# Routed rows transposed by DMA instead of by TensorE, expert 0 loaded early, copies moved, in a sandwich layer on eight cores

## What was changed

Routed rows are transposed by DMA from xr, by the SyncE queue, up to two blocks ahead, into xTb or xT by turns (xTb lies where xb1 was, which is free by then); TensorE's transposes and ScalarE's copies of the routed blocks go. In block 15 the weights of expert 0 are loaded by plain DMAs as the slabs come free; once wix is known the indirect loads of the first routed block follow, and by the altered index table they move nothing where that block's expert is 0. The x1 rows of the last stage get a semaphore of their own, which ScalarE waits for ahead of the residual, and VectorE no longer waits for them. The copies of the shared second half: the four down slabs move into the attention stage, at three copies a block; five gate/up slabs are no longer copied but loaded as f32; the other six stay behind routed blocks 1 and 2, and those behind blocks 5 and 6 go.

```diff
@@ -124,6 +124,8 @@
 
     ohl = [sb(f"ohl{i}", 4 * 128, F16, xnT_at + 1024 * i)[0] for i in range(4)]
     ohh = [sb(f"ohh{i}", 4 * 256, F16, xb_at[1] + 2048 * i)[0] for i in range(4)]
+
+    xTb, _ = sb("xTb", HC * TB, BF16, xb_at[1])
     iot, _ = sb("iot", 256, BF16, slot0)
     lst, _ = sb("lst", 256, F16, slot0 + 512)
     sel, _ = sb("sel", 2 * 2 * NR, F16, slot0 + 1024)
@@ -215,7 +217,9 @@
         d_wdb, d_shb = sem("d_wdb"), sem("d_shb")
         d_ys = [sem(f"d_ys{i}") for i in range(3)]
         d_fl = [sem(f"d_fl{i}") for i in range(2)]
+        d_fx = [sem(f"d_fx{i}") for i in range(2)]
         d_xtl = sem("d_xtl")
+        d_xtt = [sem(f"d_xtt{i}") for i in range(2)]
         d_out = [sem(f"d_out{i}") for i in range(2)]
 
 
@@ -229,14 +233,13 @@
         def dn_bank(n):
             return ps[DN[n % 2] if n < 8 * S0 else DN4[(n - 8 * S0) % 4]]
 
-        def xt_at(k):
-
-
-            return 4 if k == NG + 1 else 1
-
         def w_loads(B):
 
-            return 1 if B < R0 else (B - R0 + 2 if B < S0 else NR + 2)
+
+            return 1 if B < R0 else (B - R0 + 3 if B < S0 else NR + 3)
+
+        def xt_of(B):
+            return xTb if R0 <= B < S0 and (B - R0) % 2 == 0 else xT
 
         block = En(nc.Block(no_gpsimd_drain=True))
 
@@ -303,8 +306,10 @@
                 elif n >= NF * S0 + 2:
                     t.wait_ge(v_act, n - 3)
                 if i == 0:
-                    if B < S0:
+                    if B < R0:
                         t.wait_ge(a_xt, 4 * (B + 1))
+                    elif B < S0:
+                        t.wait_ge(d_xtt[B % 2], 32 * ((B - R0) // 2 + 1))
                     else:
                         t.wait_ge(d_xtl, 16 * (B - S0 + 1))
                 bank = gu_bank(n)
@@ -312,7 +317,7 @@
                     for hc in range(HC):
                         m = t.matmul(bank[:, part * 256:(part + 1) * 256],
                                      wgu[i][:, hc * 256 + part * 128: hc * 256 + part * 128 + 128],
-                                     xT[:, hc * 256:(hc + 1) * 256],
+                                     xt_of(B)[:, hc * 256:(hc + 1) * 256],
                                      start=(hc == 0), stop=(hc == HC - 1))
                 m.then_inc(p_gu, 1)
 
@@ -344,10 +349,7 @@
 
                 k = j + 1
                 tt, half = divmod(b, 2)
-                if j < R0:
-                    t.wait_ge(v_xn2, 2 * j + tt + 1)
-                else:
-                    t.wait_ge(d_xr[j % 2], 32 * ((j - R0) // 2 + 1))
+                t.wait_ge(v_xn2, 2 * j + tt + 1)
                 if b == 0:
                     t.wait_ge(a_xt, 4 * j)
                     t.wait_ge(a_pt, 8 * min(k + 1, NG))
@@ -355,7 +357,7 @@
                     t.wait_ge(a_exp, 8 * min(k + 1, NG))
                     t.wait_ge(v_lg, max(0, min(k - 1, NG)))
                     t.wait_ge(v_rk, max(0, min(k - 1, NG)))
-                if b == 3 and j >= NG - 1:
+                if b == 3 and j == NG - 1:
                     t.wait_ge(a_xt, 4 * j + 2)
                 bank = xbk(j)[b]
                 for h in range(8):
@@ -432,8 +434,8 @@
                     if B >= 0:
                         gate_up(B, i)
                 for i in range(8):
-                    if 0 <= i - xt_at(k) < 4 and 1 <= k <= S0:
-                        block_transposes(k - 1, i - xt_at(k))
+                    if 1 <= i < 5 and 1 <= k <= NG:
+                        block_transposes(k - 1, i - 1)
                     if i in (5, 6) and k + 1 < NG:
                         attn_transposes(k + 1, i - 5)
                     if i == 6 and 1 <= k <= NG:
@@ -511,6 +513,7 @@
             def residual(g, tt):
                 n = 2 * g + tt
                 s.wait_ge(v_ln4, n + 1)
+                s.wait_ge(d_fx[tt], 16 * (g + 1))
                 s.activation(fr1[tt][:, :], fx1[tt][:, :], AF.Identity,
                              bias=ln3[:, 6 + tt: 7 + tt]).then_inc(a_res, 1)
 
@@ -534,8 +537,8 @@
                         silu_part(B, NF - 1)
                     if i == 6 and B >= S0:
                         residual(B - S0, 0)
-                    if 0 <= i - xt_at(k) < 4 and 1 <= k <= S0:
-                        block_evict(k - 1, i - xt_at(k))
+                    if 1 <= i < 5 and 1 <= k <= NG:
+                        block_evict(k - 1, i - 1)
                     if i in (5, 6) and k + 1 < NG:
                         attn_evict(k + 1, i - 5)
                     if i >= 1 and 0 <= B < S0:
@@ -840,7 +843,9 @@
                 settle()
                 mark(v.tensor_reduce(tb(3), A3, axis=AX.X, op=ALU.add))
                 settle()
-                mark(v.memset(tbe[:, 4 * 40: 4 * 40 + 1], 0.0))
+
+                mark(v.tensor_scalar(tbe[:, 4 * 40: 4 * 40 + 1], tbe[:, 3 * 40: 3 * 40 + 1], 0.0,
+                                     None, op0=ALU.is_equal))
                 mark(v.tensor_tensor(tbe[:, 4 * 40 + 1: 4 * 40 + NR], tbe[:, 3 * 40 + 1: 3 * 40 + NR],
                                      tbe[:, 3 * 40: 3 * 40 + NR - 1], op=ALU.is_equal))
                 mark(v.tensor_tensor(A3, blk(3), apx(cst, C_JB, [[0, NR], [1, NE]]),
@@ -925,7 +930,7 @@
                 n = 2 * g + tt
                 if q == 0:
                     if c == 0:
-                        v.wait_ge(d_fl[tt], 32 * (g + 1))
+                        v.wait_ge(d_fl[tt], 16 * (g + 1))
                     v.wait_ge((d_fra, d_frb)[c][tt], 16 * (g + 1))
                     settle()
                 a = slice(q * 512, (q + 1) * 512)
@@ -1094,7 +1099,10 @@
                                 sdn_in[512 + o: 512 + o + 128, :]).then_inc(d_shb, 16)
 
             def load_second(i):
-                if i < NF:
+                if i < 5:
+                    g.dma_start(wgu[i][:, :],
+                                sgu_in[(NF + i) * 128:(NF + i + 1) * 128, :]).then_inc(d_w[i], 16)
+                elif i < NF:
                     g.dma_start(wgu[i][:, :], sgu_d[i * 128:(i + 1) * 128, :]).then_inc(d_w[i], 16)
                 else:
                     o = (i - NF) * 128
@@ -1106,6 +1114,14 @@
                     g.wait_ge(p_gu, NF * B + i + 1)
                 else:
                     g.wait_ge(p_dn, 8 * B + 4 + i - NF + 1)
+
+            def load_zero(i):
+
+                if i < NF:
+                    g.dma_start(wgu[i][:, :], wgu_in[i * 128:(i + 1) * 128, :]).then_inc(d_w[i], 16)
+                else:
+                    o = (i - NF) * 128
+                    g.dma_start(wdn[i - NF][:, :], wdn_d[o: o + 128, :]).then_inc(d_w[i], 16)
 
             def load_routed(j, i):
                 r = j - R0
@@ -1121,7 +1137,8 @@
 
             def fetch_rows(j):
                 r = j - R0
-                g.wait_ge(p_xt, 4 * (j - 1))
+                if r >= 2:
+                    g.wait_ge(d_xtt[j % 2], 32 * (r // 2))
                 for tt in range(2):
                     g.indirect_dma_start(
                         xr[j % 2][:, tt * D:(tt + 1) * D], None, xn2_d[:, :],
@@ -1152,27 +1169,38 @@
                 load_x(k + 2)
                 if k >= 2:
 
-                    for n in range((k - 2) * 32 // 12, (k - 1) * 32 // 12):
-                        cast_down(n)
+                    for n in range(3 * (k - 2), 3 * (k - 1)):
+                        if n < 4 * NE:
+                            cast_down(n)
+                        else:
+                            cast_shared(NF + n - 4 * NE)
+            for i in range(15):
+                if i == 8:
+                    g.wait_ge(v_tix, 1)
+                    g.wait_ge(p_xt, 4 * NG)
+                    for p in range(2):
+                        g.wait_ge(d_xn2[p], 32 * (NG // 2))
+                    fetch_rows(R0)
+                if i == NF:
+                    g.wait_ge(d_wdb, 16 * 4 * NE)
+                slab_free(R0 - 1, i)
+                load_zero(i)
+            fetch_rows(R0 + 1)
             g.wait_ge(v_wix, 1)
-            for j in range(R0, S0):
+            for i in range(15):
+                g.wait_ge(d_w[i], 16 * 2)
+                load_routed(R0, i)
+            for j in range(R0 + 1, S0):
+                if j + 1 < S0:
+                    fetch_rows(j + 1)
                 for i in range(15):
-                    if j == R0 and i == 3:
-                        g.wait_ge(v_tix, 1)
-                        for p in range(2):
-                            g.wait_ge(d_xn2[p], 32 * (NG // 2))
-                        fetch_rows(j)
-                    if i == (10 if j == R0 else 0) and j + 1 < S0:
-                        fetch_rows(j + 1)
-                    if i == NF and j == R0:
-                        g.wait_ge(d_wdb, 16 * 4 * NE)
                     slab_free(j - 1, i)
                     load_routed(j, i)
-                for i in {1: range(4), 2: range(4, 8), 5: range(8, 12),
-                          6: range(12, 15)}.get(j - R0, ()):
+                for i in {1: (5, 6, 7), 2: (8, 9, 10)}.get(j - R0, ()):
                     cast_shared(i)
```

(24 more changed lines are left out.)

## The program it belongs to

```python
x = x + _layernorm(attention(_layernorm(x)))       # dilated attention, 16 heads, segments of 512
h = _layernorm(x)                                  # layer norms without scale or bias
logits = h @ gate_weight.T                         # 8 experts
topk_w, topk_idx = top_k(softmax(logits), 2)
gu = einsum('th,efh->tef', h, gate_up_weights)     # H 2048, F 1408
act = silu(gu[..., :F]) * gu[..., F:]
y = einsum('tef,te,ehf->th', act, combine, down_weights)
sgu = h @ shared_gate_up.T                         # shared expert, width 2 * F
y = y + (silu(sgu[:, :Fs]) * sgu[:, Fs:]) @ shared_down.T
x = x + _layernorm(y)
```

## The kernel as it stood

| | before |
|---|---|
| time, median of 3 | 4575.93 us (4572.02 to 4589.38) |
| profiled execution | 4582.08 us; span of the slowest core, 3: 4580.2 us |
| spans of cores 0 to 7 | 4464.1, 4487.3, 4579.8, 4580.2, 4467.0, 4503.0, 4530.0, 4523.7 us |
| granted clock of cores 0 to 7 | 0.988, 0.986, 0.977, 0.977, 0.989, 0.986, 0.984, 0.985 |
| TensorE busy (core 3) | 4367.6 us, 95% of the span |
| VectorE, ScalarE, GpSimd busy | 34%, 23%, 17% |
| DMA engines busy, 500 to 800 us / 1400 to 3400 us | 0.89 / 0.49 |
| TensorE waits for the routed gate/up weights, cores 0 to 3 and 5 to 7 | 9.0, 30.6, 50.5, 49.1, 23.5, 48.4, 36.7 us (core 4: not among its longest) |
| on core 3: load of x1 rows (fx) in the last stage, 512 KB | 21.4 us from issue to landing |

### Its profile

One profiled execution on the slowest core, in us unless ns is written; L12 is line 12 of the kernel. 1 busy time (PEld: TensorE's weight loads), 2 busy tenths in 40 slices (PEclk: granted clock), 3 DMA queues, 4 the chain that ended last, 5 costly groups with the idle time before them and its releaser, 6 DMA issues.

```text
span 4580.2 us, 90882 instructions; the slowest of 8 cores (4464.1 to 4580.2 us)
## 1 busy us (share of the span) xinstructions
PE 4367.6 (95%) x35258; PEld 3292.9 (72%) x35258; DVE 1565.1 (34%) x4258; ACT 1066.9 (23%) x1939; POOL 780.1 (17%) x841
## 2 busy tenths in 40 slices
PE   3999999999899799999999999999999999999997
PEld 2777877777677577777777777777777766677765
DVE  6677677676200000000000000000000356545656
ACT  3344344342112112222222222222122111111111
POOL 0000000000232222222222222222222000000000
PEclk7999999999999899999999999999999999989999
DMA  9888989872984958237382717171113745555444
GB/s 159 158 154 143 150 154 158 134 147 75 186 133 96 179 95 187 68 90 174 78 185 69 194 56 199 51 203 44 35 37 123 243 153 160 165 184 178 156 162 158
DMA packets 177488, 626.61 MB, mean 137 GB/s; under 512 B 81744, under 2 KB 82000, under 8 KB 134736
## 3 DMA queue, kind: packets, MB, share of 16 engines
q0 software_dynamic: 117168, 354.23, 41.3%
q1 hardware_dynamic: 59904, 266.59, 16.9%
HBM read 1512.33 MB, written 262.67 MB: 388 GB/s over the span
## 4 chain that ended last, share of the span: by engine, by line
PE 70%; DVE 15%; DMA 8%; issue 4%; ACT 1%; another core or an unknown queue 1%; DVEq 1%; SPq 0%; ACTq 0%; POOL 0%; POOLq 0%
PE ps L313 48%; PE ps L337 19%; DMA fx<-x_d 6%; DVE st L679 2%; DVE fy L942 2%; PE ps L362 2%; DVE fy L932 2%; DVE st L944 1%; DVE frb L965 1%; DMA wdn<-wdn_d,wix 1%; DVE rsm L574 1%; DVE rsm L572 1%; DVE ln L576 1%; DVE st L646 1%
## 5 line engine op out<-in xcount | busy, mean ns | idle before, releaser
L313 PE MATMUL ps<-xT,wgu 128*128 128x256 bf16 x24992 | 2796.8, 274 | 77.6 <-DMA wgu<-wgu_in,wix 49.1
L313 PEld LDWEIGHTS ps<-xT,wgu 128*128 128x128 bf16 x24992 | 2451.7, 98 | 392.0 <-issue 84.5
L337 PE MATMUL ps<-wdn,act 128*128 128x512 bf16 x6248 | 1412.8, 381 | 23.0 <-DVE fy L942 14.4
L337 PEld LDWEIGHTS ps<-wdn,act 128*128 128x128 bf16 x6248 | 600.2, 98 | 701.2 <-issue 65.7
L603 DVE TENSOR_TENSOR act<-sil,ps 128x256 bf16<-128x256 f32 x605 | 253.3, 420 | 2399.7 <-ACT sil L457 2399.7
L457 ACT ACTIVATE sil<-ps 128x256 f32<-128x256 f32 x605 | 230.4, 383 | 1744.0 <-PE ps L313 1709.9
L1114 POOL DMA_INDIRECT wgu<-wgu_in,wix x429 | 424.1, 989 | 1213.5 <-PE ps L313 971.8
L486 ACT ACTIVATE ys<-ps 128x512 f32<-128x512 f32 x440 | 261.1, 594 | 336.6 <-PE ps L337 297.9
L495 ACT ACTIVATE xT<-ps 128x1024 bf16<-128x1024 bf16 x220 | 225.0, 1024 | 356.1 <-PE ps L362 356.1
L1118 POOL DMA_INDIRECT wdn<-wdn_d,wix x156 | 154.1, 988 | 660.5 <-PE ps L337 657.6
L514 ACT ACTIVATE fra<-fx,ln 128x2048 f32<-128x2048 bf16 x32 | 64.1, 2002 | 486.1 <-DVE ln L956 486.1
(11 more groups left out here) (137 smaller groups left out, 1618.8 us busy)
## 6 DMA issues: line engine op xcount, KB each, us to landing
yr_d<-ys SPq DMA_DIRECT2D x156, 512.0 KB, 2.7
wdn_d<-wdn_in POOLq DMA_DIRECT2D x32, 1408.0 KB, 37.7
ysh_d<-ys SPq DMA_DIRECT2D x64, 512.0 KB, 4.6
fy<-ysh_d SPq DMA_DIRECT2D x32, 1024.0 KB, 19.6
out<-frb SPq DMA_DIRECT2D x32, 1024.0 KB, 6.5
xb<-x POOLq DMA_DIRECT2D x32, 512.0 KB, 11.0
x_d<-xb SPq DMA_DIRECT2D x32, 512.0 KB, 5.8
xn_d<-xr SPq DMA_DIRECT2D x32, 512.0 KB, 4.0
```

The lines of the kernel that those rows point to most:

```text
L313: m = t.matmul(bank[:, part * 256:(part + 1) * 256], wgu[i][:, hc * 256 + part * 128: hc * 256 + part * 128 + 128], xT[:, hc * 256:(hc + 1 ...
L337: m = t.matmul(bank[:, :], act[:, fc * 256 + tt * 128: fc * 256 + tt * 128 + 128], wdn[h4][:, fc * 512:(fc + 1) * 512], start=(fc == 0), s ...
```

## Timing with the edit

New time over old: 1.0288, so slower.

The kernel became slower: the ratio to the kernel before is 1.0288, 95% interval 1.0219 to 1.0357. Two runs took 4701.38 and 4707.59 us, against a median of 4573.98 us of the kernel before (4 runs).

A forecast was written before the change was run, and what follows sets the result against it. The prediction took TensorE to bound the kernel in the routed blocks. Its terms summed as 4576 - 70 - 40 - 8 - 20 + 20 = 4458 us, range 4405 to 4530 us.

The forecast's parts named there:

- The transposes on TensorE are worth 70 us: Routed blocks: removing four groups of eight transposes, 0.45 us each, from 39 blocks saves 70 us on every core.
- Some 2 us at each of seven changes: DMA rings, full when an expert changes: 1 MB of transposed rows per block costs some 2 us at each change.
- The way to a slower kernel: Slow two-byte DMA transposes make each of 39 routed blocks wait some 6 us: 234 us more, 4690 us; slower 0.07.
- 40 us for a stall: Core 3's wait for routed weights from 1573 us, just after copies of the second half, goes away: 40 us off.
- 8 us gained at the first routed block: First routed block's smaller stall: loading expert 0 earlier starts its loads only about 10 us sooner, counted as 8 us.
- 20 us in the last stage: Last stage: starting without x1 rows returns about half of TensorE's 19.9 and 14.4 us waits, with some clock 20 us.
- the costs: Transposed rows on the DMA rings and four more copies in the attention stage (5 us): about 20 us added.
- about 4390 us: The core without the stall, at 4464 us before, should come to about 4390 us and not set the end.

## Looking back

### Why the prediction was wrong

The prediction was 4458 us, faster by 2.6%; the kernel took 4701 to 4708 us, slower by 2.9%.

**Main cause: the transposes stand in one queue with the stores, and take 62 us to issue when an expert loads.** SyncE issues in order. In the load of the first new expert, the two transposes of a block held its queue from 1514.18 to 1575.98 us on core 2, the slowest; the four stores of results behind them did not go, the three buffers that these stores empty (ys) stayed full, ScalarE stopped in a copy to ys, the silu behind it was not done, VectorE made no act and so did not free the PSUM bank that the next gate/up matmuls write, and TensorE stood. Such stops came seven times, at each change of expert, and cost 265 us on core 2 (blocks of 87 to 101 us instead of 57.4 us). With nothing changed but the place of the transposes in SyncE's queue, behind the third store of a block, the kernel took 4458.71 and 4466.38 us, and TensorE's waits for act in the routed stage fell from 249.9 to 1.7 us, while the transposes still held the queue for 55.74 us at the same change.

Point by point:

- **The transposes on TensorE are worth 70 us: right.** Ordinary routed blocks went from 59.2 to 57.4 us, 67 us over the 37 blocks 17 to 53.
- **"Some 2 us at each of seven changes" for the transposed rows on full rings: the step that failed.** Each change cost 29 to 44 us on core 2. The term names 1 MB of traffic, gives no working for the 2 us, and puts at nothing what stands behind the transposes in SyncE's queue: the stores, which I did not look at. The traffic alone was nearly what I assumed: with the transposes moved behind the third store, the seven blocks at a change were 25 us over 57.4 us in sum, against 14 us forecast. The stores stood still so long because the issue was slow. During a load the trace shows 460 packets of the transposes beside 461 of the weights in 20 us, 0.12 MB beside 3.38 MB: the share is by packets, and theirs are about 28 times smaller. The Trainium skill, "DMA: Bandwidth & Descriptors", section "Queues, rings and completion order", says that a DMA engine takes turns between its queues packet by packet; these counts agree. The Trainium skill says in "Advanced Engine Details and Errata", section "X-Bar Transpose (TRN2)", that transposing DMAs are as fast as regular ones. This trace does not agree: on free rings the transposes moved at 205 GB/s (1616.6 to 1618.2 us) and the plain store behind them at 362 GB/s (1622.2 to 1623.4 us), and the two of a block took 5.4 us to issue there, 62 us beside a load.
- **The way to a slower kernel had the wrong shape.** I feared some 6 us in each of 39 blocks, waiting for rows or weights, 4690 us in all. It was seven large stops, and TensorE waited for neither: the rows were a block ahead, and the stop came round through the stores. That the measured time lies near 4690 us is chance.
- **40 us for a stall that I put down to the copies of the shared weights, which the change moves: right, as far as the runs show.** With TensorE's transposes put back and the copies left in their new place, no routed block from 17 to 53 of core 2 was longer than 59.2 us; before, the block of the first change took 102.9 us. The copies were not tried apart from the early load.
- **8 us gained at the first routed block by loading expert 0 early: wrong in sign.** Blocks 15 and 16 of core 2 went from 139.3 to 166.6 us. In the changed kernel TensorE waited 45.8 us for the rows, which their DMA transposes, beside the loads, made ready only at 1243.8 us. Behind this lies a second cause, which comes out when TensorE transposes: the change sends for the same block 15 indirect loads that move nothing, they stand behind all of expert 0's weights, and the block waits for them. The first landed at 1241.85 us and the block started at 1243.5 us; with the empty loads left out as well it started at 1217.4 us, and the kernel took 4483.54 us instead of 4511.74 to 4514.49 us. The transposes by DMA were not run without the empty loads.
- **20 us in the last stage, where VectorE no longer waits for the x1 rows: 59 us on core 2, most of it not from the semaphore.** Putting the x1 rows back on the shared semaphore gave back 17 us on core 2 and 14 us on core 3, one run. Part of the rest is the clock: in the kernel before the granted clock of core 2 was 0.81 from 3950 to 4100 us, between its levels of 1.2 and 2.4 GHz (TensorE was busy 45.4 of the 50 us before, at 1.00), and 1.00 on core 0 in the same time; 150 us x 0.19 = 28 us is an estimate from this. What remains is open. Cores 0, 1, 4 and 5 of the kernel before took only 938 to 939 us for this stage with the shared semaphore, where VectorE waited 1.1 us at most for the x1 rows, and 947 to 956 us after the change: there the stage gained nothing.
- **Costs not in the sum:** the first block of the last stage took 68.8 us instead of 57.4 us. The trace shows a gather of the first results landing 30.08 us after its issue, behind the weight loads on its queue, and VectorE waiting for it ahead of act. With TensorE transposing again the block still took 66.8 us, so the transposes by DMA are not the cause; no run isolates it.

The sum of 4458 us is about what the kernel reaches once the transposes stand behind the third store, in part by luck. Core 2 was then 118 us shorter than in the profile before: 24 us longer at blocks 15 and 16 (forecast: 8 us shorter), 78 us shorter over blocks 17 to 54 (forecast: 70 + 40 us, less the costs), 61 us shorter in the last stage (forecast: 20 us), 3 us at the start. Core 0, which had no stall of 40 us before, went only from 4464.1 to 4448.3 us, where I had expected about 4390 us.

### What to carry to other kernels

Before a transfer is put into an engine's queue, look at what stands behind it there, and ask how long its issue can take when the rings are full: put what frees a buffer ahead of what has time. Price a DMA beside heavy loads by packets, not by bytes. A load that moves nothing still lands behind everything ahead of it in its queue, so a block should not wait for one.

### What was not expected of the hardware

- The issue of one DMA transpose of 512 KB took 3.2 us in the median and up to 42.8 us while weights loaded; SyncE issued nothing else in that time.
- Two DMA queues shared the engines one packet for one packet (461 and 460 in 20 us), though the packets of one were about 28 times larger.
- With no other traffic on the rings the DMA transposes moved at 205 GB/s, the plain store behind them at 362 GB/s.
- An indirect load whose indices are all out of bounds landed after 25.29 us, when the loads ahead of it were done; from 1400 to 3400 us, where most of these loads are empty, the median was 2.1 us.
